# A mixer and slot-expert layer: finer front and tail, score constants added by VectorE, score pairs moved between experts

## The edit

It has five parts. (1) Constants: a pair no longer begins with a matmul of the constants; these are made in all 128 rows, copied once, and VectorE adds them as it moves a pair to SBUF, in a third operation per pair. (2) Places of the pairs: two pairs stand in the pause of expert 13 and two in that of expert 14, none behind expert 13, and pair 6 stands between the two gate matrices of expert 15. (3) Front: x's first half comes in two loads and is worked off in two parts; the norm of x1's first half and both copies of its transpose go to ScalarE; the two last halves swap the way in which their variance is taken, and the scores of half 2 begin ahead of the transposes of half 3. (4) The Silu warm-up goes from the end of the front to the start of the slot phase. (5) Tail: three parts (2, 2 and 4 tiles) in place of two halves, and the output bias is added by VectorE to the values instead of by matmuls with one row.

```diff
-BETWEEN = {13: (2,), 14: (5,), 15: (6, 7)}
-AFTER = {12: (0, 1), 13: (3, 4)}
+WITHIN = {15: (6,)}
+BETWEEN = {13: (2, 3), 14: (4, 5), 15: (7,)}
+AFTER = {12: (0, 1)}
...
+PARTS = ((0, OT), (OT, OT), (HT, HT))
...
-        load_x(0)
+        for k in range(2):
+            at = slice(k * OT, (k + 1) * OT)
+            sp.dma_start(X[:, 0, at], x[0].rearrange("p (j d) -> p j d", d=D)[:, at]).then_inc((x_loaded[0], sem.x_loaded4)[k], 16)
...
+        def norm_x1_0():
+            act.wait_ge(sem.x1_norm, 2)
+            act.wait_ge(sem.x1_ready, 1)
+            for j in range(HT):
+                last = a.activation(t.n2[:, 0, j], X[:, 0, j], ACT.Identity, scale=t.x1_r[:, 0, j:j + 1],
+                                    bias=t.x1_v[:, 0, 1, j:j + 1])
+            last.then_inc(sem.n2_act, 1)
...
+        def scale_p(b):
+            act.wait_ge(sem.sum_made, 2 * b + 2)
+            a.activation(pT[:, 1], pT[:, 1], ACT.Identity, scale=t.rcp[:, b, 1:2]).then_inc(sem.pb_scaled, 1)
...
         gates(3, [1])
+        norm_x1_0()
         keep_n2T(0)
         square_x1(1)
-        a.activation(t.warm[:, :], t.zero[:, :], ACT.Exp)
         normed_h(2)
         keep_n2T(1)
         normed_h(3)
-        square_x1(2)
+        square_x1(3)
+        a.activation(t.warm[:, :], t.zero[:, :], ACT.Exp)
         keep_n2T(2)
         keep_n2T(3)
         exponentials(0)
+        scale_p(0)
         keep_p(0)
         exponentials(1)
+        scale_p(1)
         keep_p(1)
         keep_u(0)
-        a.activation(t.warm2[:, :], t.zero[:, :], ACT.Silu)
         keep_u(1)
 
     @block.vector
     def _(dve):
         v = nc.vector
 
...
-        stats_x(0)
-        norm_x(0)
+        stats_x(0, range(0, OT))
+        stats_x(0, range(OT, HT))
+        norm_x0(0)
+        norm_x0(1)
         keep_nT(0)
...
         recurrence(2, [1])
-        norm_x1(0)
         recurrence(3, [0])
         residual(1)
         recurrence(3, [1])
-        keep_n2T(0)
         stats_h(2)
+        stats_h(3)
         norm_x1(1)
-        stats_h(3)
+        residual(2)
         keep_n2T(1)
-        residual(2)
+        stats_x1(2)
+        residual(3)
+        norm_x1(2)
         smallest(0)
-        residual(3)
-        stats_x1(3)
-        norm_x1(2)
+        keep_n2T(2)
         norm_x1(3)
-        keep_n2T(2)
         smallest(1)
         keep_n2T(3)
         guard(0)
...
-        v.tensor_copy(t.selrow[:, :], t.zero[:, 0:1].to_broadcast([P, P])).then_inc(sem.sel_built, 1)
-        dve.wait_ge(sem.sel_built, 1)
-        v.tensor_scalar(t.selrow[0:1, :], t.ident[0:1, :], 0.0, 1.0, ALU.mult, ALU.add)
-        v.tensor_scalar(t.selrow[32:33, :], t.ident[32:33, :], 0.0, 1.0, ALU.mult, ALU.add).then_inc(sem.sel_built, 1)
...
-        transposed_x(0)
+        pe.wait_ge(sem.n_dve, 1)
+        transposed(t.n[:, 0], TN[0], range(0, OT))
+        pe.wait_ge(sem.n_dve, 2)
+        transposed(t.n[:, 0], TN[0], range(OT, HT)).then_inc(sem.tn_done, 1)
...
         projection(3, 1, *gated(6))
+        tokens_of_h(2, (sem.y_ready, 2))
         transposed_x1(0, (sem.y_ready, 1))
-        tokens_of_h(2, (sem.y_ready, 2))
         tokens_of_h(3, *gated(7))
         scores(0, *gated(8))
         transposed_x1(1, *kept2(1))
         scores(1, (sem.y_ready, 3))
         busy(PAUSE)
         transposed_x1(2, *kept2(2))
+        scores(2, *kept2(3), rows=[0])
         transposed_x1(3, (sem.y_ready, 4))
-        scores(2, *kept2(3))
+        scores(2, rows=[1])
         scores(3, *kept2(4))
         probabilities(0)
         weighted_sums(0, 0)
...
-    ST_BANK, SB_BANK = (0, 1), (2, 0)
+    ST_BANK, SB_BANK, OUT_BANK = (0, 1, 3), (2, 0, 1), (3, 2, 0, 1)
...
+        part_two(0)
+        scaled_early(0)
+        part_two(1)
+        scaled_early(OT)
+        root_out(0)
+        root_out(1)
+        part_two(2)
+        scaled_early(HT)
+        scaled_early(HT + OT)
+        for i in range(2, len(outs)):
+            root_out(i)
...
+        a.activation(t.warm2[:, :], t.zero[:, :], ACT.Silu)
         act.wait_ge(sem.o_step, 1)
         a.activation(t.o[:, :], ps[0:TOK, O_BANK, 0:D], ACT.Copy).then_inc(sem.o_kept, 1)
...
-        for h in range(2):
-            keep_sT(h)
+        keep_sT(0)
+        keep_sT(1)
         exp_late(0)
+        keep_sT(2)
         keep_values(0)
+        exp_late(1)
         keep_values(1)
-        exp_late(1)
         keep_pT(0)
         keep_pT(1)
-        for i in range(len(outs)):
-            if i >= 2:
-                keep_pT(i)
-            if i >= AHEAD:
-                square_out(i - AHEAD)
-        for i in range(len(outs) - AHEAD, len(outs)):
-            square_out(i)
+        square_out(0)
+        exp_late(2)
+        square_out(1)
+        keep_pT(2)
+        for i in range(3, len(outs)):
+            keep_pT(i)
+            square_out(i - 1)
+        square_out(LAST)
 
     @block.vector
     def _(dve):
                             ps[:, RES, 0:C * ROWS].rearrange("p (c n) -> p c n", c=C)[:, :, at],
...
-        def split_rows(row, n, hi, kept):
-
-            cols = B * H * n
-            row = row.rearrange("p b q -> p (b q)")
-            v.tensor_copy(t.crow_t[32:64, 0:cols], ps[32:64, GA, 0:cols]).then_inc(hi, 1)
-            v.tensor_copy(row[0:32], ps[0:32, GA, 0:cols])
-            dve.wait_ge(hi, 1)
-            v.tensor_tensor(row[32:64], ps[32:64, GA, 0:cols], t.crow_t[32:64, 0:cols], ALU.subtract).then_inc(kept, 1)
...
-            v.tensor_reduce(t.mxA[:, at], scores, AX, ALU.max).then_inc(sem.mxA_made, 1)
+            row = t.crowA[:, 2 * i // T].rearrange("p (h q) -> p h q", q=NA)
+            v.tensor_tensor(p[:, at, :, 0:NA], scores, row.unsqueeze(1).to_broadcast([P, 2, H, NA]), ALU.add) \
+                .then_inc(sem.sA_added, 1)
+            dve.wait_ge(sem.sA_added, i + 1)
+            v.tensor_reduce(t.mxA[:, at], p[:, at, :, 0:NA], AX, ALU.max).then_inc(sem.mxA_made, 1)
             dve.wait_ge(sem.mxA_made, i + 1)
-            v.tensor_tensor(p[:, at, :, 0:NA], scores, t.mxA[:, at].unsqueeze(3).to_broadcast([P, 2, H, NA]),
+            v.tensor_tensor(p[:, at, :, 0:NA], p[:, at, :, 0:NA], t.mxA[:, at].unsqueeze(3).to_broadcast([P, 2, H, NA]),
...
         for e in range(E):
+            for i in WITHIN.get(e, ()):
+                softmax_early(i)
             add_bias(e)
             gate(e)
...
-                split_rows(t.crowA[:, :, :], NA, sem.cA_hi, sem.cA_kept)
+                v.tensor_copy(t.crowA[:, :, :].rearrange("p b n -> p (b n)"), ps[:, GA, 0:B * H * NA]).then_inc(sem.cA_kept, 1)
...
+        def biased_values(b):
+            dve.wait_ge(sem.nv_kept, b + 1)
+            v.tensor_tensor(nv[0:NQ, b, 0], nv[0:NQ, b, 0], t.bo_h[0:NQ, :], ALU.add).then_inc(sem.nv_made, 1)
...
         late_maximum(0)
         late_shifted(0)
+        late_factors(0)
+        scaled_early(0)
         late_maximum(1)
-        late_factors(0)
-        scaled_early(0, 0)
         late_shifted(1)
-        scaled_early(0, 1)
+        biased_values(0)
         late_factors(1)
-        scaled_early(1, 0)
-        scaled_early(1, 1)
+        biased_values(1)
+        scaled_early(OT)
+        late_maximum(2)
+        late_shifted(2)
         dve.wait_ge(sem.x1_moved, 16 * (U + B))
-        for i in range(len(outs)):
+        add_out(0)
+        late_factors(2)
+        scaled_early(HT)
+        scaled_early(HT + OT)
+        for i in range(1, len(outs)):
             add_out(i)
 
     @block.tensor
                               t.UT[:, c, h * NQ:(h + 1) * NQ, :].rearrange("p q b -> p (q b)"),
                               start=(c == 0), stop=(c == C - 1), skip_group_check=True)
...
+                if n:
+                    scored(WITHIN.get(e, ()))
...
-            mm(ps[:, bank, 0:count * width], t.selrow[:, :],
-               t.crowA[:, b].unsqueeze(1).to_broadcast([P, count, width]), start=True, stop=False, skip_group_check=True)
             for j in range(count):
                 for c in range(C):
                     last = mm(ps[:, bank, j * width:(j + 1) * width], t.n2T[:, b, c, (first + j) * P:(first + j + 1) * P],
-                              t.mA[:, b, c], start=False, stop=(c == C - 1), skip_group_check=True)
+                              t.mA[:, b, c], start=(c == 0), stop=(c == C - 1), skip_group_check=True)
...
-        pe.wait_ge(sem.wo_step, 3)
-        pe.wait_ge(sem.ones_made, 1)
-        for b in range(B):
+        scores_late(2, 0, [1])
+        scores_late(2, 1)
+
+        def values(b):
+
+            pe.wait_ge(sem.cB_kept, 1)
+            pe.wait_ge(sem.wo_step, 3)
             pe.wait_ge(sem.vb_made, b + 1)
             for f in range(C):
-                mm(ps[:, GA + 1 + b, f * D:(f + 1) * D], t.ones[:, :], t.bo_h[0:1, :], start=True, stop=False,
-                   skip_group_check=True)
                 last = mm(ps[:, GA + 1 + b, f * D:(f + 1) * D], t.vb[:, b, f].rearrange("p h q -> p (h q)"), c_wo[:, f],
-                          start=False, stop=True, skip_group_check=True)
```

(96 more changed lines are left out.)

221 lines of the change are left out of this document (110 added, 111 removed).

## The computation

```python
h    = scan over tokens of h_t = (1 - z_t) * h_(t-1) + z_t * htilde_t,  z = sigmoid(xn Wz + bz), htilde = xn Wh + bh,  xn = LN(x)
x1   = x + LN(h);   x2 = LN(x1)                       # x: (16, 1024, 256)
o    = slot_query + MHA(slot_query, x2, x2)           # 16 slots, 16 heads of 16, 1024 keys  (dispatch)
for each of 16 experts (one slot each, D=256, F=1024):
    o[e] += (silu(LN(o[e]) W1 + b1) * silu(LN(o[e]) Wg + bg)) W2 + b2
out  = x1 + LN(MHA(x2, o, o))                         # 1024 queries, 16 keys, 16 heads  (combine)
```

## The kernel as it stood

| | |
|---|---|
| time, median of 2 runs | 262.17 us (261.36 to 262.99) |
| profiled execution | 249.8 us; span of its slowest core 248.2 us (cores 240.9 to 248.2) |
| busy share of the span | PE 84%, PEld 56%, DVE 54%, ACT 30%, POOL 17% |
| PE of the expert matmuls | wait for expert pages 4.8 us, for DVE's hgT 6.0 us |
| DMA engines, mean busy share in 40 slices | 6999999999994925665999999999999960000134 |
| granted PE clock in the same slices | 9959999997997999999999997897999996776999 |

### Its profile

One profiled execution on the slowest core, in us unless ns is written; L12 is line 12 of the kernel. 1 busy time (PEld: TensorE's weight loads), 2 busy tenths in 40 slices (PEclk: granted clock), 3 DMA queues, 4 the chain that ended last, 5 costly groups with the idle time before them and its releaser, 6 DMA issues.

```text
span 248.2 us, 4494 instructions; the slowest of 8 cores (240.9 to 248.2 us)
## 1 busy us (share of the span) xinstructions
PE 208.2 (84%) x1534; PEld 138.6 (56%) x1534; DVE 133.2 (54%) x328; ACT 74.3 (30%) x168; POOL 42.8 (17%) x81
## 2 busy tenths in 40 slices
PE   6299999968859999868997969679879799899991
PEld 6174564435454688545654535256657576249880
DVE  0556776899894823134555542022564465398453
ACT  0114336665905414022222111010110190215561
POOL 2118423403130000100010000002000002033642
PEclk9959999997997999999999997897999996776999
DMA  6999999999994925665999999999999960000134
GB/s 132 298 360 331 335 318 342 312 346 334 321 365 127 256 87 182 232 265 219 301 297 340 314 351 335 342 343 335 343 335 345 326 251 3 0 0 1 51 121 169
DMA packets 10150, 62.47 MB, mean 252 GB/s; under 512 B 1136, under 2 KB 1136, under 8 KB 3472
## 3 DMA queue, kind: packets, MB, share of 16 engines
q1 hardware_dynamic: 10128, 62.18, 74.9%
HBM read 57.98 MB, written 4.19 MB: 251 GB/s over the span
## 4 chain that ended last, share of the span: by engine, by line
PE 60%; DVE 14%; DMA 10%; issue 7%; ACT 5%; POOL 2%; DVEq 1%; POOLq 0%; SPq 0%; ACTq 0%
PE ps L1316 8%; PE ps L703 8%; DMA expert_page<-experts 8%; PE ps L1521 6%; PE ps L748 6%; PE ps L726 5%; PE ps L1331 4%; PE ps L1416 3%; PE ps L687 3%; PE ps L1274 3%; DMA xt<-x 3%; PE ps L1397 3%; DVE x_st L475 2%; DVE sg L1073 2%; PE ps L1506 2%
## 5 line engine op out<-in xcount | busy, mean ns | idle before, releaser
L1316 PE MATMUL ps<-expert_page,hT 128*32 128x256 f32 x512 | 35.6, 411 | 5.5 <-DMA expert_page<-experts 4.8
L949 ACT ACTIVATE sg<-sg 128x512 f32<-128x512 f32 x16 | 10.1, 630 | 77.8 <-DVE sg L1073 77.8
L703 PE MATMUL ps<-nT,w 128*128 128x512 f32 x64 | 30.1, 622 | 0.0
L1316 PEld LDWEIGHTS ps<-expert_page,hT 128*32 128x32 f32 x512 | 19.6, 116 | 16.8 <-issue 10.0
L1331 PE MATMUL ps<-expert_page,hgT 128*32 128x256 f32 x256 | 19.0, 398 | 7.3 <-DVE hgT L1084 6.0
L1073 DVE TENSOR_TENSOR sg<-ps,bias 128x512 f32<-128x512 f32 x16 | 11.0, 689 | 25.0 <-PE ps L1316 24.9
L703 PEld LDWEIGHTS ps<-nT,w 128*128 128x128 f32 x64 | 12.4, 201 | 14.0 <-issue 14.0
L726 PE MATMUL ps<-n2T,mk 128*128 128x512 f32 x32 | 16.4, 665 | 1.1 <-DVE n2T L558 1.1
L1331 PEld LDWEIGHTS ps<-expert_page,hgT 128*32 128x32 f32 x256 | 8.7, 113 | 15.2 <-issue 12.9
L687 PE MATMUL ps<-ident,n 128*128 128x128 f32 x64 | 9.9, 306 | 8.2 <-DVE n L494 5.1
L1521 PE MATMUL ps<-nv,pT 128*128 128x256 f32 x64 | 15.5, 392 | 0.0
(11 more groups left out here) (177 smaller groups left out, 330.3 us busy)
## 6 DMA issues: line engine op xcount, KB each, us to landing
expert_page<-experts SPq DMA_DIRECT2D x48, 1024.0 KB, 21.8
xt<-x SPq DMA_DIRECT2D x4, 512.0 KB, 11.1
x_kept<-xt SPq DMA_DIRECT2D x4, 512.0 KB, 15.3
xt<-x_kept SPq DMA_DIRECT2D x2, 1024.0 KB, 25.0
out<-xt SPq DMA_DIRECT2D x8, 256.0 KB, 2.5
comb_w<-comb_w SPq DMA_DIRECT2D x1, 1155.0 KB, 17.7
w<-mix_w SPq DMA_DIRECT2D x1, 1044.0 KB, 9.6
slot_w<-slot_w SPq DMA_DIRECT2D x1, 786.0 KB, 34.2
```

The source lines that it names most:

```text
L703: last = mm(ps[:, PROJ[u][e] + k, :], w[:, c, e * P:(e + 1) * P], t.nT[:, u % 2, c], start=(c == 0), stop=(c == C - 1))
L949: a.activation(t.sg[:, q], t.sg[:, q], ACT.Silu).then_inc(sem.ug_silu, 1)
L1316: last = mm(ps[ROWS * j:ROWS * (j + 1), UG + q, n * D:(n + 1) * D], t.hT[:, c, e * ROWS:(e + 1) * ROWS], w[:, c, j * D:(j + 1) * D], start ...
```

## Forecast, written ahead of the run

It took a TensorE chain with VectorE links to bound the kernel, the page stream nearly level beside it. Front 5.5, experts 2 and tail 3 us sum to 10.5, of which 10 were kept: 252.0 us, range 246.5 to 258.0.

## Timing with the edit

Run time went down by 0.65%.

| | before | after |
|---|---|---|
| time, median of all runs | 259.89 us (248.44 to 266.24, 34 runs) | 249.15 us (247.29 to 258.36, 35 runs) |
| ratio after to before | | 0.9935 (95% interval 0.991 to 0.996) |
| span of the slowest core in the profile | 248.2 us | 247.1 us |

The change is worth 0.65%, about 1.6 us, where 10 us were forecast.

A forecast was written before the change was run, and what follows sets the result against it.

The forecast's parts named there:

- 5.5 in the front: Front: earlier first tokens' work, one norm off VectorE with earlier half 2 scores, and the table load off the chain, together.
- a norm leaves VectorE and that the scores of half 2 no longer wait for both last norms: Late front: statistics (1.42 us) and the norm of x1 (1.40 us) stand on the chain; relieving this was taken as 3 us.
- the 1.5 us forecast: Head of the front: halving the first load and its statistics brings the work begun at 14.65 us about 1.5 us forward.
- net 2 us in the experts, less where the page stream sets the pace: Experts: a constant copy, constants' matmuls and pairs behind expert 13 leave the path, pair 6 joins it; net 2 us.
- a few us ahead at expert 15: Experts: lead of the arriving page stream over TensorE; the 2 us gain would be less where that stream sets the pace.
- the table load of 1.28 us leaves the chain: End of the front: the load stands ahead of the slot's copy and leaves the chain, 1.28 us.
- 3 us in the tail: Tail: 3.3 us of one-row matmuls go and outputs begin earlier, but VectorE's serial softmax may hold TensorE up; 3 us.
- Its fear that the clock in the tail stays low: Tail, in the about 263 us case: TensorE waits 4 us for VectorE and its clock stays low longer; no separate chance.

## Looking back

### Why the prediction was wrong

It forecast 252 us from about 262, a gain of 10 us made of 5.5 in the front, 2 in the experts and 3 in the tail. The measured ratio is 0.9935, 1.6 us. By milestones, as means of the eight cores of each profile, the first expert begins 0.7 us later, the experts take 0.1 us longer and the tail is 1.2 us shorter, 0.4 us in all in these two profiles. Against its term of the sum, the front is thus 6.2 us short, the experts' stage 2.1 and the tail 1.8. That the 249.15 us of after lie in the range of 246.5 to 258.0 is luck: the forecast started from 262.17 us, while the profiled execution of before took 249.8 us, and 10 us less than that would be 240.

**The main cause: the later part of the front became 2.7 us longer, where it was to become 3 us shorter. The step that a norm leaves VectorE and that the scores of half 2 no longer wait for both last norms, taken as 3 us, failed in sign.** From the start of VectorE's statistics of the second half's recurrence to the first transposes of the probabilities the kernel took 37.1 us before and 39.8 us after; over all traces it is 36.9 us with the old front (28 cores) and 39.7 us with the new (40 cores). With the old front put back into the kernel after, it took 37.2 us (4 cores), against 39.9 us (2 cores) for the kernel after on the same chip, so it is the new front that costs this time. The forecast had seen statistics (1.42 us) and a norm (1.40 us) on the chain, and took what leaves VectorE and what no longer waits for the last norms as won. The head did win: the statistics began 1.3 us earlier over all traces (43.8 to 42.5 us), near the 1.5 us forecast. But TensorE's waits behind them grew from 6.7 to 9.2 us:

| what ended TensorE's wait (us, mean of 8 cores) | before | after |
|---|---|---|
| VectorE's recurrence | 3.0 | 0 |
| norms of x1 on VectorE | 2.6 | 1.6 |
| norm of x1's first half on ScalarE | 0 | 2.1 |
| copies of the transposes of x1 | 1.1 | 4.5 |
| scaling of the probabilities on ScalarE | 0 | 1.0 |

The wait for the recurrence is gone, but the norm that left VectorE is now waited for on ScalarE, and the copies cost 3.4 us more. The last half's norm now stands on VectorE behind the copy of the third half's transposes, and ends at 74.3 us in place of 71.5; the exponentials begin at 77.7 us in place of 74.7. They had been hidden under TensorE's scores, and with the scaling behind them on ScalarE they now end last: on all eight cores TensorE waits 1.04 us for them, where before it went from the scores to the transposes without a pause. Which of these orders costs how much was not isolated, but for one: with VectorE's copy of the second half's transposes put back ahead of the residual, the same way took 39.4 us, so this copy is worth 0.4 us of the 2.7. Whether the old front makes the whole faster could not be settled: with it in place single cores took 244.1 us in the mean, as without.

**Step "net 2 us in the experts, less where the page stream sets the pace": two limits stood at expert 15, and each alone takes the whole gain.** Moving the pairs into pauses and dropping the constants' matmuls did shorten TensorE's chain: from the end of expert 12 to the end of expert 14 it took 19.4 us before and 15.9 us after. Expert 15 gave it back, with 9.3 us in place of 6.1.

The first limit is pair 6 between the two gate matrices. It was charged with 1.30 us of TensorE and about 1 us for VectorE's added work. With the refills of pages halved (each brings half of its matrix, and the experts compute with mixed weights), so that no page is waited for, experts 13 and 14 win 3.8 us, expert 15 still takes 9.0 us against 5.9 of the kernel before, and the stage from expert 0 to the last expert's result takes 84.0 us in both. With pair 6 moved into the pause as well, expert 15 takes 6.2 us. In the trace the pair delays the second gate matrix by 1.5 us; its three VectorE operations of about 0.56 us each stand ahead of expert 15's biases; and the last down matmuls run at half clock behind 2.27 us of idleness (1.93 us in place of 1.07). TensorE's granted clock fell after such waits in another run too: with pair 6 in the pause and full pages, a wait of 2.37 us was followed by 0.50 of the full clock, and two pairs took 4.35 us in place of 2.87. The Trainium skill, "TensorE: Matmul & The Clock Gate", section "What's actually happening", says that the default state is throttled and activity releases the throttle; the trace agrees with its two levels, 0.50 being 1.2 GHz.

The second limit is the stream of pages, the condition that the forecast named and priced at nothing. It had a TensorE wait of only 4.8 us for pages and a stream "a few us ahead at expert 15". But three of the eight cores of before already waited 0.2 to 0.6 us for a gate page of expert 15, and after the change all eight did, 1.4 us in the mean. Halved refills shorten the stage by 7.7 us, from 91.7 to 84.0 us in the kernel before, more than the 5.2 us of waits for pages that its trace shows in the mean of the cores. And taking pair 6 out of expert 15 won nothing with full pages (the stage took 92.0 us, with waits of about 2 us for the second gate page), but 2.8 us in expert 15 with halved refills. So neither the pages alone nor the pair alone is the reason. In two more traces with the new places and full pages experts 13 to 15 took 23.9 and 24.7 us, against 25.5 before, so up to 1.5 us may have come through. The DMA engines moved 335 to 343 GB/s from 140 us to 180 us on all cores of both kernels. The Trainium skill, "HBM Reference", section "Specifications (TRN2)", gives about 358 GB/s as the effective share of a core when both cores of a pair stream; the trace is 4 to 6% under that.

**Step "the table load of 1.28 us leaves the chain": right.** The time from the probabilities to expert 0 went from 28.2 us to 27.0 us. The Trainium skill, "ScalarE: Activation LUTs", section "What ACT_TABLE_LOAD costs", has about 1283 ns for the load itself and further time for a drain; what came back here is the load alone. The 1.3 us were used up by the late front: expert 0 began 0.7 us later in the mean of the cores of the two profiles (0.2 us over all traces).

**Step "3 us in the tail": right in sign, mis-sized.** The tail took 44.9 us before and 43.7 us after (44.7 and 44.2 us over all traces with either tail). The one-row matmuls, 3.3 us, went, but TensorE's waits in the tail rose from 1.9 to 4.2 us in the mean of the eight cores. Most of them, 2.7 us, end with ScalarE's copy of the transposed probabilities and 0.8 us with VectorE's scaling: VectorE works the three parts of the softmax off one after the other, and ScalarE's exponentials of the third part stand ahead of one of its copies. The forecast had named this wait and priced it too low. Its fear that the clock in the tail stays low did not come true: from 218 to 232 us it was 0.76 to 1.00 on the eight cores before and 0.88 to 1.00 after.

One reading was off without bearing on the result: the DMA engines are nine tenths busy from about 118 us on, not 112.

### What to carry to other kernels

When a stage is shortened or its work moved to another engine, list what ran hidden under it, for that is what will end last; here the exponentials, 3 us later, and the norm on its new engine. Where a stream of loads runs level with a compute chain, price a gain in the chain by the lead of the stream at the place where the gain would come through, not by the waits of the old order; halving the loads shows in one run how much lies behind them. A filler between two matmul groups also puts its follow-up work ahead of the next stage on the engine that serves both, so it belongs where that engine has nothing due. And where two limits stand at one place, lifting one alone shows nothing: lift both before calling either harmless.

### What the runs showed that was not expected

With pages out of the way, moving pair 6 from between the gate matrices into the pause shortened expert 15 by 2.8 us, and the way from there to the result by 0.6 us, more than twice the 1.5 us that the pair takes on TensorE. And a wait for a page can be paid twice: 2.37 us of waiting, and then 1.5 us more for the two pairs behind it at the halved clock (4.35 us in place of 2.87), on five of six cores.
